# A cross-attention and mixture-of-experts kernel: the expert's down product turned around, and 160 slots split as 128 and 32

**Trace summary.** How to read it: one execution, slowest core, us unless ns; L and a number is a source line. 1 busy time by engine, 2 the same in 40 slices (tenths; PEclk the granted TensorE clock), 3 DMA queues, 4 the chain that set the end, 5 groups by cost and what they waited for, 6 DMA issues and landing times.

```text
span 2144.1 us, 48521 instructions
## 1 busy us (share of the span) xinstructions
PE 1950.9 (91%) x19329; PEld 1610.9 (75%) x19344; DVE 1407.3 (66%) x2536; ACT 971.0 (45%) x1429; POOL 494.2 (23%) x603
## 2 busy tenths in 40 slices
PE   0048999999999999999999999799999999999997
PEld 0026568767766866776786687499999999999996
DVE  5887575567557556655644553388878878878874
ACT  8654222222222222221221121277777877877874
POOL 2100210210112021011102101433334334334332
PEclk9989999999999999999999999899999999999998
DMA  9935312212222221221112014499999999999993
GB/s 381 359 90 167 93 54 70 89 69 62 70 80 60 70 90 50 68 81 69 50 50 79 34 47 158 128 301 326 329 334 323 326 338 319 329 339 320 326 339 71
DMA packets 144405, 371.95 MB, mean 173 GB/s; under 512 B 18128, under 2 KB 18160, under 8 KB 144272
## 3 DMA queue, kind: packets, MB, share of 16 engines
q1 hardware_dynamic: 122352, 311.14, 41.1%
q0 software_dynamic: 20736, 58.81, 12.9%
q10 hardware_dynamic: 1184, 0.15, 0.0%
HBM read 314.76 MB, written 55.35 MB: 173 GB/s over the span
## 4 chain that ended last, share of the span: by engine, by line
PE 78%; DVE 7%; issue 7%; DMA 4%; POOL 2%; SPq 1%; ACT 0%; ACTq 0%; POOLq 0%; DVEq 0%
PE ps L1270 48%; PE ps L1281 10%; PE ps L1464 10%; PE ps L1308 3%; PE ps L1434 2%; DMA W<-in_ctx_in 2%; PE ps L1413 2%; PE ps L1335 1%; PE ps L1353 1%; DMA BIG<-in_ctx_in 1%; DVE st L990 1%; POOL slots L511 1%; DVE X L986 1%; POOL rs L504 1%; DMA X<-in_x 1%
## 5 line engine op out<-in xcount | busy, mean ns | idle before, releaser
L1270 PE MATMUL ps<-XT,W 128*128 128x256 f16 (+1 forms) x12288 | 1121.6, 253 | 9.3 <-DVE W L1208 5.0
L1270 PEld LDWEIGHTS ps<-XT,W 128*128 128x128 f16 x12288 | 1026.5, 98 | 95.4 <-issue 19.4
L1208 DVE SCALAR_TENSOR_TENSOR W<-BIG,W 128x2048 f16<-128x2048 f32 x192 | 435.3, 2292 | 1.5 <-issue 1.4
L787 ACT ACTIVATE W<-BIG 128x2048 f16<-128x2048 f32 x192 | 365.1, 1904 | 0.0
L1281 PE MATMUL ps<-W,HH 128*128 128x512 f16 x1536 | 342.8, 380 | 11.4 <-DVE sc L1110 7.5
L246 POOL TENSOR_TENSOR expo<-expo 128x1 f32<-128x1 f32 x159 | 104.6, 658 | 880.0 <-ACT X L823 374.7
L1281 PEld LDWEIGHTS ps<-W,HH 128*128 128x128 f16 x1536 | 149.6, 98 | 190.1 <-issue 20.2
L729 ACT ACTIVATE SG<-ps 128x256 f32<-128x256 f32 x128 | 49.1, 384 | 475.3 <-PE ps L1270 475.3
L1135 DVE SCALAR_TENSOR_TENSOR SG<-ps,SG 128x256 f32<-128x256 f32 x128 | 54.3, 424 | 269.8 <-ACT SG L729 269.8
L1464 PE MATMUL ps<-HH,W 128*128 128x160 f16 x3072 | 217.9, 233 | 0.0
L1464 PEld LDWEIGHTS ps<-HH,W 128*128 128x128 f16 x3072 | 213.4, 98 | 0.2 <-DVE HH L1237 0.2
(11 more groups left out here) (167 smaller groups left out, 1900.7 us busy)
## 6 DMA issues: line engine op xcount, KB each, us to landing
BIG<-in_w_gate SPq DMA_DIRECT2D x64, 1024.0 KB, 10.1
BIG<-in_w_up SPq DMA_DIRECT2D x64, 1024.0 KB
BIG<-in_w_down SPq DMA_DIRECT2D x64, 1024.0 KB
X<-in_x SPq DMA_DIRECT2D x16, 1024.0 KB, 5.1
X<-in_mask POOLq DMA_DIRECT2D x16, 1024.0 KB, 8.3
xn_rows<-FR SPq DMA_DIRECT2D x32, 512.0 KB
out_rows<-X SPq DMA_DIRECT2D x32, 512.0 KB
W<-in_x SPq DMA_DIRECT2D x6, 2048.0 KB, 19.3
```

What stands on the lines that cost most here:

```text
L787: ac.activation(dst, stage, ACT.Copy, scale=W_SCALE).then_inc(x_hi, 1)
L1208: ve.scalar_tensor_tensor(out=lo[cut], in0=src, scalar=W_SCALE, in1=hi[cut], op0=ALU.mult, op1=ALU.subtract).then_inc(x_lo, 1)
L1270: ins = te.matmul(out_ps, a[:, k, cols], b[:, k, :], start=n == 0, stop=n == len(steps) - 1)
```

**Old kernel.**

- median of 3 runs: 2148.41 us (2147.27 to 2150.02)
- profiled execution, its own time / span: 2145.67 us / 2144.1 us
- mean granted TensorE clock: 0.987 of full speed
- TensorE matmuls busy: 1950.9 us, 91%
- TensorE weight loads busy: 1610.9 us, 75%
- VectorE busy: 1407.3 us, 66%
- ScalarE busy: 971.0 us, 45%
- GpSimd busy: 494.2 us, 23%
- DMA: 371.95 MB, mean 173 GB/s over the span
- 1530 to 1800 us (experts): TensorE, VectorE, ScalarE busy: 267.82, 216.56, 211.03 of 270 us
- same stretch: DMA: share 1.04, 329 GB/s

**Computes.**

```python
x = x + fp8(layernorm(x)) @ fp8(ctx)                 # batch of 4: (1024 x 1024) @ (1024 x 1024)
h = layernorm(x)
# shared expert, width 1024
shared = silu(h @ shared_gate.T) * (h @ shared_up.T) @ shared_down.T
# 32 routed experts, width 512; each token picks 4 experts, each expert keeps the first C = 160 tokens
topk_idx, topk_w = router(h, router_w, e_bias)       # sigmoid scores, 8 groups, best 3 groups, top 4
Xp = h[slots_token].reshape(E, C, d)
G = einsum('ecd,edi->eci', Xp, W_gate)
U = einsum('ecd,edi->eci', Xp, W_up)
Y = einsum('eci,eid->ecd', silu(G) * U, W_down)
out = zeros.at[slots_token].add(Y.reshape(E * C, d) * slots_w[:, None])
x = x + out + shared
```

**Patch.**

- Experts: the 160 slots are 128 main rows and 32 tail rows, in the gather, the transposes and the scatter. The down product has the hidden values as the stationary operand and the weights as the moving one, so rows come out directly: 24 matmuls of 128 rows x 512 columns for the main rows, and 48 of 32 rows x 256 columns for the tail. The four column quarters of the tail go to the four quarters of the PSUM partitions, and ScalarE moves them to 32 partitions with four copies. The transposes of the result go.
- The slot table is read by five DMAs instead of one; expert weights are rearranged on the host so that each partition's piece is one 8 KB stretch.
- The two parts of the router's logits go to different halves of the partitions.
- Routing steps are placed earlier, and the down product of the shared expert waits for the first step of the slot computation instead of the last.
- The first stage finds the scale of x before that of ctx and rounds the first two tiles of x before ctx.

The core of the diff (the rest moves the functions of the first stage and splits `residual` and `shift` in parts):

```diff
-        tab = sb("tab", [HC, COLS, 2], F32)
-        gidx = sb("gidx", [HC, COLS], U32)
-        sidx = sb("sidx", [HC, COLS], U32)
-        wts = sb("wts", [HC, COLS], F32)
-        gix = sb("gix", [HC, 4], U32)
-        six = sb("six", [HC, 4], U32)
+        tab = sb("tab", [P, E, 2, 2], F32)
+        gidx = sb("gidx", [P, COLS], U32)
+        sidx = sb("sidx", [P, COLS], U32)
+        wts = sb("wts", [P, 3 * E], F32)
+        gix = sb("gix", [P, 4], U32)
+        six = sb("six", [P, 4], U32)
...
-        ybuf = [X[0:HC, b * 2048:(b + 1) * 2048].rearrange("p (t d) -> p t d", t=2) for b in range(2)]
-        xg = [FR[0:HC, b * 2048:(b + 1) * 2048].rearrange("p (t d) -> p t d", t=2) for b in range(2)]
-        yT = [HH[:, h * KS * G + KI * C:h * KS * G + KI * C + 8 * C].bitcast(F32).rearrange("p (k t) -> p k t", k=4)
-              for h in range(2)]
-        DOWN_BANKS = (4, 5, 7, 4)
-        ROW_BANKS = (2, 3, 6, 7)
-        DOWN_ORDER = [(q, 0, k) for q in range(3) for k in range(KI - 1)]
-        for q in range(4):
-            DOWN_ORDER += [(q, 0, k) for k in range(KI - 1 if q < 3 else 0, KI)] + [(q, 1, k) for k in range(KI)]
-        logit_ps = PS[2][0:2 * E, 0:G]
+        ybuf = [X[:, b * 2048:b * 2048 + D] for b in range(2)]
+        ytail = [X[0:TC, b * 2048 + D:b * 2048 + 2 * D] for b in range(2)]
+        xg = [FR[:, b * 2048:b * 2048 + D] for b in range(2)]
+        xgt = [FR[0:TC, b * 2048 + D:b * 2048 + 2 * D] for b in range(2)]
+        et_tail = PS[6][:, 0:KD * TC]
+        dn_tail = PS[7][:, 0:TD]
+        logit_ps = PS[2][:, 0:G]
...
-        LOADS = [("x", 0), ("b", 0), ("x", 1), ("b", 1), ("x", 2), ("c", 0), ("x", 3), ("c", 1), ("x", 4), ("c", 2),
-                 ("x", 5), ("c", 3), ("x", 6), ("c", 4), ("x", 7), ("c", 5), ("b", 2), ("b", 3)]
-        PEAKS = [("b", 0), ("x", 0), ("b", 1), ("x", 1), ("c", 0), ("x", 2), ("c", 1), ("x", 3), ("c", 2), ("x", 4),
-                 ("c", 3), ("x", 5), ("c", 4), ("x", 6), ("c", 5), ("b", 2), ("b", 3), ("x", 7)]
+        LOADS = [("x", 0), ("b", 0), ("x", 1), ("x", 2), ("b", 1), ("x", 3), ("c", 0), ("x", 4), ("c", 1), ("x", 5),
+                 ("c", 2), ("x", 6), ("c", 3), ("x", 7), ("c", 4), ("c", 5), ("b", 2), ("b", 3)]
+        PEAKS = [("b", 0), ("x", 0), ("x", 1), ("b", 1), ("x", 2), ("c", 0), ("x", 3), ("c", 1), ("x", 4), ("c", 2),
+                 ("x", 5), ("c", 3), ("x", 6), ("c", 4), ("c", 5), ("x", 7), ("b", 2), ("b", 3)]
...
+        def et_part(view, s):
+            return view[:, 4 * s:4 * s + 4, 0:P] if s < 2 else view[:, :, P:C]
+        def et_bank(s):
+            return (PS[2 + s][:, :] if s < 2 else et_tail).rearrange("p (k t) -> p k t", k=4 if s < 2 else KD)
...
-                if m < 4:
-                    src = rows((w_gate, w_up)[m // 2], e * D + (m % 2) * 512, 512)
-                    dst = ew_stage[m].rearrange("p (k i) -> p k i", k=4)
-                else:
-                    src = rows(w_down, e * I + (m % 2) * 256, 256)
-                    dst = ew_stage[m].rearrange("p (k i) -> p k i", k=2)
-                sp.dma_start(dst, src.rearrange("(k p) i -> p k i", p=P)).then_inc(ld_ew[m], 16)
+                src = rows((w_gate, w_up, w_down)[m // 2], (e * 2 + m % 2) * P, P)
+                sp.dma_start(ew_stage[m], src).then_inc(ld_ew[m], 16)
...
-                sp.dma_start(tab[:, :, :], slot_dram.rearrange("(c p) w -> p c w", p=HC)).then_inc(ld_tab, 16)
+                slots = slot_dram.rearrange("(e s) w -> s e w", e=E)
+                sp.dma_start(tab[:, :, 0, :], slots[0:P]).then_inc(ld_tab, 16)
+                for c in range(TQ):
+                    sp.dma_start(tab[c * TC:(c + 1) * TC, :, 1, :], slots[P:C]).then_inc(ld_tab, 16)
...
-                for blk in range(2):
-                    gp.indirect_dma_start(out=xg[b][:, blk, :], out_offset=None, in_=xn_dram[:, :],
-                                          in_offset=bass.IndirectOffsetOnAxis(ap=gix[:, 2 * b + blk:2 * b + blk + 1],
-                                                                              axis=0),
+                for dst, count, u in ((xg[b], P, 0), (xgt[b], TC, 1)):
+                    at = gix[0:count, 2 * b + u:2 * b + u + 1]
+                    gp.indirect_dma_start(out=dst, out_offset=None, in_=xn_dram[:, :],
+                                          in_offset=bass.IndirectOffsetOnAxis(ap=at, axis=0),
                                           bounds_check=T - 1, oob_is_err=False).then_inc(ld_xg[b], 16)
...
+                for src, count, u in ((ybuf[b], P, 0), (ytail[b], TC, 1)):
+                    at = six[0:count, 2 * b + u:2 * b + u + 1]
+                    gp.indirect_dma_start(out=out[:, :], out_offset=bass.IndirectOffsetOnAxis(ap=at, axis=0),
+                                          in_=src, in_offset=None, bounds_check=T + C - 1,
                                           oob_is_err=True, compute_op=ALU.add).then_inc(st_y[b], 16)
...
-            def product_out(e, q):
-                act.wait_ge(x_dn, e * 4 + (q + 1))
-                wait(act, x_tr, e * 4)
-                ac.activation(yT[q // 2][:, 2 * (q % 2):2 * (q % 2) + 2, :],
-                              PS[DOWN_BANKS[q]][:, 0:2 * C].rearrange("p (k t) -> p k t", k=2),
-                              ACT.Copy).then_inc(x_yt, 1)
             def rows_out(e, b, u):
-                hf, blk = u // 2, u % 2
                 settle(act)
                 if u == 0:
                     wait(act, st_y[b], (e - b) * 16)
-                act.wait_ge(x_tr, e * 4 + (u + 1))
-                ac.activation(ybuf[b][:, blk, hf * HALF:(hf + 1) * HALF], PS[ROW_BANKS[u]][0:HC, :], ACT.Copy,
-                              scale=wts[:, bass.ds(e * 2 + blk, 1)]).then_inc(x_y, 1)
-            def expert(e, b, before=True, more=True):
+                act.wait_ge(x_dn, e * 3 + (u + 1))
+                if u < 2:
+                    ac.activation(ybuf[b][:, u * HALF:(u + 1) * HALF], PS[4 + u][:, :], ACT.Copy,
+                                  scale=wts[:, bass.ds(e * 3 + u, 1)]).then_inc(x_y, 1)
+                    return
+                for c in range(TQ):
+                    part = slice(c * TC, (c + 1) * TC)
+                    ins = ac.activation(ytail[b][:, c * TD:(c + 1) * TD], dn_tail[part, :], ACT.Copy,
+                                        scale=wts[part, bass.ds(e * 3 + u, 1)])
+                ins.then_inc(x_y, 1)
...
-                product_out(e, 0)
-                product_out(e, 1)
-                product_out(e, 2)
-                if more:
                     ew_hi(e + 1, 1 - b, 4)
-                product_out(e, 3)
-                for u in (0, 1):
+                for u in range(3):
                     rows_out(e, b, u)
                 if more:
                     ew_hi(e + 1, 1 - b, 5)
...
-                ch.link(ve.tensor_tensor(e_pr[:, :, :, :], e_eq[:, :, :, :],
-                                         pos_ps.unsqueeze(2).to_broadcast([P, NT, TOPK, E]), ALU.mult))
+                ve.tensor_tensor(e_pr[:, :, :, :], e_eq[:, :, :, :],
+                                 pos_ps.unsqueeze(2).to_broadcast([P, NT, TOPK, E]), ALU.mult).then_inc(d_pos, 1)
+                dve.wait_ge(d_pos, g + 1)
...
+                    if ic == (5 if front else 2):
+                        route_picks()
...
-                    if ic == 6 and not front:
+                    if ic == 4 and not front:
                         route_slots(g)
...
-                                ins = te.matmul(logit_ps, rw[:, k, :], xT[v][:, k, :], start=k + v == 0,
-                                                stop=k == KD - 1 and v == 1)
+                                ins = te.matmul(logit_ps[2 * E * v:2 * E * (v + 1), :], rw[:, k, :], xT[v][:, k, :],
+                                                start=k == 0, stop=k == KD - 1)
                         ins.then_inc(pe_lg, 1)
...
-                        pe.wait_ge(d_route, g + 1)
+                        pe.wait_ge(d_pos, g + 1)
...
-                for s in range(3):
-                    for k in range(3 if s < 2 else 2):
-                        for blk in range(2):
-                            kk = 3 * s + k
-                            ins = te.transpose(PS[(2, 3, 6)[s]][:, k * C + blk * HC:k * C + (blk + 1) * HC],
-                                               xg[b][:, blk, kk * P:(kk + 1) * P], identf[0:HC, 0:HC])
+                for s in range(2):
+                    for k in range(4):
+                        ins = te.transpose(PS[2 + s][:, k * P:(k + 1) * P], xg[b][:, (4 * s + k) * P:(4 * s + k + 1) * P],
+                                           identf[:, :])
                     ins.then_inc(x_xt, 1)
+                for k in range(KD):
+                    ins = te.transpose(et_tail[:, k * TC:(k + 1) * TC], xgt[b][:, k * P:(k + 1) * P], identf[0:TC, 0:TC])
+                ins.then_inc(x_xt, 1)
...
-            def rows_transpose(e, hf, after=None):
-                pe.wait_ge(x_yt, e * 4 + (2 * hf + 2))
```

(171 more changed lines are left out.)

105 lines of the change are left out of this document (39 added, 66 removed).

**After the run.** New time over old: 0.9698, so faster.

The changed kernel takes 2083.57 us (median of four executions; 2081.55 to 2084.99) against 2148.04 us for the kernel before (four executions too), a ratio of 0.9698 with a 95% interval of 0.9681 to 0.9715: 64 us or 3.0% less.

What follows compares the result with a forecast made beforehand. TensorE sets the expert loop's pace, with VectorE's split capping the gain. Experts 35, logits 14, routing 7, gather 6 and start 3 us: 2148 - 65 = 2083, with some left for DMA 2090 us, range 2060 to 2118.

Steps and rivals of the forecast that it cites:

- the groups: Stage before the experts: logit matmuls in pairs, near 14 us less; routing step 7 us; wait before first gather some 6 us.
- the 32 experts: Expert loop: each loses 1.04 us of transposes inside its gate phase and some 0.1 us, 32 x 1.1 = 35 us less.
- 7 us on top for DMA: Whole kernel: some time left for DMA asked to deliver faster, so 2083 us became a forecast of 2090 us.
- The overlap of the tail product: Expert down product: four matmuls to different partition quarters run beside each other, so twelve rounds cost about 2 us.
- the way in which the change would have been slower: Experts: 32-partition matmuls do not overlap, each expert grows 2.2 us, logits gain nothing, about 2200 us; chance of slower 0.11.
- VectorE's chain caps the gain: Experts: VectorE's split of the next weights allows the gate product only 9.0 us after input transposes began, against TensorE's 8.6 us.
- its two terms: Per expert: 1.04 us of transposes inside the gate phase, and some 0.1 us from input transposes to next gate product.
- The logits: Groups: the sixteen logit matmuls of a group run in pairs, near 0.9 us x 16 = 14 us less.
- The routing wait: Groups: TensorE's wait for the routing step goes, 4.1 us in nine groups, near 7 us in all.
- The first gather: Before the experts: its 13.3 us wait shrinks by some 6 us, part lost to a table read in five pieces.
- The start: First stage: the reordered start gives perhaps 3 us, an estimate, since input DMA and VectorE's rounding still bound it.

**Why the prediction was right, and which sizes were off.**

The forecast was 2090 us in a range of 2060 to 2118, faster: a sum of 2083 us, and 7 us on top for DMA. The kernel takes 2083.57 us, down from 2148.04. The direction, the reason for it and the limit behind it held. That the sum itself came out to the microsecond is luck, as its errors cancelled: the groups gave 45.6 us where 27 were forecast, against 24.0 instead of 35 from the 32 experts and 5.4 us lost instead of 3 gained at the start.

**Main cause.** TensorE set the pace of both long stages, and the change takes work and waits from it: 45.6 us in the groups and 21.4 us in 31 of the 32 experts, by the first products of the stages in both traces. Of the 45.6 us the traces give 7.8 us to the first group, 25.8 us to the next fourteen (1.84 us each), and 12.8 us to the last group with the first gather behind it; 0.8 us are lost ahead of the first logits, where the same 48 matmuls take 7.74 us at a mean granted clock of 0.68 instead of 6.93 us at 0.76. In the last group some 2.4 us are lost too: its last 192 gate and up matmuls take 23.4 us instead of 21.0, with gaps for which the profile names no wait. Why is open. (Timeline: start us, us.)

```profile
1301.49 17.95 PE L1277 MATMUL ps<-XT,W 128*128 128x256 f16 x163
1319.73 0.98 PE L1277 MATMUL ps<-XT,W 128*128 128x256 f16 x5 [0.28 <-issue]
1321.15 0.50 PE L1277 MATMUL ps<-XT,W 128*128 128x256 f16 x3 [0.45 <-issue]
```

**The overlap of the tail product: right.** The forecast was about 2 us for 48 matmuls of 32 rows by 256 columns to four quarters of the PSUM partitions; the trace has 1.50 us. With all of them sent to one quarter they took 5.42 us and the kernel 2181.8 us. So the way in which the change would have been slower was real, forecast at about 2200 us with the logits serial too. The Trainium skill, page "TensorE: Matmul & The Clock Gate", section "Measured speedup vs the span model", gives 2.38 times for three column tiles of 32 and a span of one matmul plus some 4 ns for each further tile. The trace agrees with the second: the four matmuls of a round start 10 ns apart from first to fourth, 3 ns or so from one to the next. Against the first it shows more, for four tiles of 256 columns: the rounds of four come every 109 ns, as single matmuls do in one quarter, and the durations of all 48 are 3.6 times apart.

**VectorE's chain caps the gain: right, a little mis-sized.** The forecast held that TensorE, with 8.6 us of work from the input transposes to the next gate product, must wait for a VectorE chain of 9.0 us, and that an expert gains only 1.1 us, 35 us in all. It gained 0.67 us, 21.4 us over 31 experts, and 24.0 us with the last. The step that failed is the size of its two terms. The transpose of result rows inside the gate phase (gate and up products, to the next input transposes) counted 0.87 us and not 1.04, as the duration of a pipelined group is longer than its place in the queue: 14.16 us became 13.29. And the part after it did not shrink by 0.1 us but grew from 8.95 to 9.14 us, since VectorE reaches the last of the four chunks of hidden values later, counted from the input transposes: in the mean of 31 experts 1.35 us after they begin instead of 1.17 (below: 1722.51, where they begin at 1721.06). From there to the next gate product it takes 7.79 us, as before (7.77). VectorE splits a weight piece, 2.28 us, between every two chunks, and with the gate phase shorter the last chunk is ready before that split ends: ScalarE has its part of it done at 1722.02 and VectorE comes to it at 1722.51, where before it was done at 1705.16 and taken at 1705.20:

```profile
1720.06 0.33 DVE L1244 TENSOR_TENSOR HH<-SG,HH 128x160 f16<-128x160 f32 x1 [0.40 <-ACT HH L837]
1720.31 2.28 DVE L1218 SCALAR_TENSOR_TENSOR W<-BIG,W 128x2048 f16<-128x2048 f32 x1
1722.51 0.32 DVE L1238 SCALAR_TENSOR_TENSOR SG<-ps,SG 128x160 f32<-128x160 f32 x1
```

The step on L1238 follows the split with no wait for ScalarE, in the second, third and fourth chunk alike; before, the second still had 0.61 us of such a wait. So from the second chunk on VectorE waits for no product of TensorE, only some 0.4 us in each chunk for a step of ScalarE, and its queue sets the time to the next gate product. (The forecast called an expert 23.5 us long; the kernel before has 23.1. Nothing in its sum rests on that.) That VectorE is the cap was shown from both sides: with 1.0 us of TensorE's work per expert left out the kernel took 2080.72 us, no change beyond the interval, and with 1.14 us of VectorE's work left out it took 2061.49 us, 22 us less.

**DMA was no limit: the 7 us added for it were not needed.** The share of the DMA engines is about 1.0 in this stage in both kernels. Yet with VectorE's work cut DMA delivered 350 GB/s instead of 337, and with the weights laid out as before, in 125488 packets instead of 68144, the kernel took 2082.6 us, the same.

**The logits: right.** Forecast 14 us; with the two parts of the logits written to one half of the partitions again the kernel took 2099.89 us, 16 us more, and the matmuls 0.121 us each instead of 0.068.

**The routing wait: right in kind, too small.** Forecast 7 us for TensorE's wait, ahead of the shared expert's down product, for the last routing step, and the kernel before has 7.5 us of it. With the wait put back the changed kernel took 2096.79 us, 13 us more. What the forecast left out: the two runs of 24 matmuls that the wait parts overlap at their seam without it (10.52 us for 48, where each half takes 5.34), near 0.17 us in each of 14 groups, and in the first group the wait is 3.8 us instead of 2.0. That makes some 12 us; the rest is within the spread of that kernel's executions, 2092.78 to 2097.98.

**The first gather: too small.** Forecast 6 us of a 13.3 us wait for the first expert's rows, for fear of the slot table read in five pieces. Reads and GpSimd's steps on the table did take longer, 13.5 us from the first read's issue to the first gather instead of 6.9. But with the routing steps of the last group placed earlier, the first read is issued 2.7 us before that group's down product begins (1322.19 against 1324.87), where it was issued 15.5 us after it had begun (1366.45 against 1351.00). All of the wait is gone: from the end of the down product to the first gate product it takes 2.9 us instead of 16.9. No kernel with the old reads or the old placement was run; this is read from the two traces.

**The start: wrong in sign.** Forecast 3 us less for finding the scale of x before that of ctx; the first gate product comes 5.4 us later, at 158.12 instead of 152.74 us. With the scale of x searched first, GpSimd's all-reduce over the partitions and its root come back only after 10.7 us, and VectorE, which could round nothing yet, waits 9.64 us:

```profile
93.55 0.38 POOL L484 PARTITION_ALL_REDUCE sc<-sc  x1 [8.74 <-DVE sc L931]
...
104.62 0.59 POOL L485 TENSOR_TENSOR sc<-sc,root 128x1 f32<-128x1 f32 x1 [10.69 <-issue]
105.25 0.15 DVE L890 TENSOR_SCALAR sc<-sc 128x1 f32<-128x1 f32 x1 [9.64 <-POOL sc L485]
```

Before, VectorE rounded the first tiles of ctx in that time, from 102.24 us on; now the rounding of ctx starts at 118.09 us, and TensorE's last cross product of group 0 comes at 142.50 instead of 136.88. The first group gives it back: from its logits to those of group 1 it takes 84.9 instead of 92.7 us, 6 us more than the 1.8 us that every group gains; in it two waits of TensorE for VectorE, 2.7 and 3.9 us, became one of 2.0. This part was read from the two traces only; no kernel with the old start was run.

**What to carry to other kernels.**

Follow the longest chain of every engine through one period, not only the busiest one: the forecast could say beforehand that little of TensorE's saving would count, because TensorE already waited 0.19 us for VectorE's last split. When a pacing engine is relieved, its saving counts only up to the next engine's chain, and that chain may itself grow, here by 0.19 us per expert. The small matmuls were cheap only because neighbours went to different quarters or halves of the PSUM partitions; the same count in one quarter took 3.6 times as long.

**What the runs showed of the hardware.**

- Matmuls of 256 moving columns start 109 ns apart when they go to the same partitions, at a granted clock of 1.00. Two of 64 stationary columns to different halves, and four of 32 to different quarters, start within some 10 ns of each other, and the next two or four 109 ns later. Busy time over count gives 1.8 times for the pairs (0.068 against 0.121 us each) and 3.6 times for the fours (1.50 against 5.42 us for 48), as it contains the end of the last matmul. The weight loads ahead of them, each of all 128 partitions, fit in the same 1.50 us.
- A DMA share of 1.0 did not mean that more could not be had: the stage went from 324 to 337 and, with VectorE relieved, to 350 GB/s at shares of 1.02, 0.99 and 1.01.
- A GpSimd copy of 128x2 integers took 2.25 us in the mean of 18 experts where that of 80x2 took 0.18 us before. In the timeline it stands beside a VectorE split of the same length; another copy of the same width, in the same experts, took 0.20 us (below it, by line over 1600 to 2000 us):

```profile
1713.14 2.29 DVE L1218 SCALAR_TENSOR_TENSOR W<-BIG,W 128x2048 f16<-128x2048 f32 x1
1713.22 2.36 POOL L559 COPY gix<-gidx 128x2 uint32 x1
```

```profile
L569 POOL COPY six<-sidx 128x2 uint32 x18 | 3.6, 199 | 0.0
```

The Trainium skill, page "SBUF — State Buffer", section "Summary: rules for kernel authors", says that a VectorE operation with two SBUF inputs and a GpSimd operation that reads SBUF block each other, the second to issue waiting until the first is done; the trace agrees, with 0.15 us between the two ends. So the moment of the copy decides, not its width. It cost nothing: TensorE never waits for a gather in the experts.
